# Two graph convolutions: the product with the low halves of the edge counts goes over at most four sources

## The chip, the cores and the metric

One Trainium2 chip, one core, one launch of one kernel. The metric is the device time of the program in microseconds; the median of several runs counts.

## What is computed

Four layers on a graph of 1250 nodes with 768 features and 20,000 edges (`src`, `dst`), each followed by a residual and a layer norm: graph attention, a plain graph convolution, a second attention, and a relational layer that ends in another graph convolution. The change touches the two convolutions. Each is, in the reference (the last one also adds its self loops in a line of its own):

```python
h = x @ W
msg = h[row] * norm[:, None]                      # norm = dinv[row] * dinv[col]
out = jax.ops.segment_sum(msg, col, num_segments=n) + b
x = _layernorm(x + out, axis=-1)
```

## The kernel before

Nodes lie in NT = 10 tiles of P = 128 (NP = 1280), features in D = 768 = 2 x HALF. The edges were turned earlier into a matrix of counts, `cnt` (16-bit integers; source in the partition, ten source tiles, 1280 targets), which holds how often each source points at each target, self loops included. A convolution is then a product of counts and rows: for each target tile, the sum over ten source tiles of counts (128 x 128) times g (128 x 768), where g is x @ W scaled by dinv.

To keep float32 accuracy with a matmul type that rounds its operands (fp32r), both sides are split: counts into `col` (rounded) and `col_lo` (count minus rounded), rows into `g` and `g_lo`. A target takes three products: `col` x `g`, `col` x `g_lo`, `col_lo` x `g`. Each is 2 halves of columns x 10 source tiles, so 60 matmuls of 384 columns, all on line L1636, into banks 2u and 2u+1 of PSUM (u alternates between targets).

Class `Convolution` stands for both: `conv1` (turn 0) behind the output projection of the first attention, `conv3` (turn 1) at the end of the program. Its engines run, in order:

- PE (`pe`): x @ W with the rows resident (L302, transposes L328), banks 4 to 7; then a loop over target pairs. A target waits for `s_cols` (its column), `s_emptied` (its banks read out), `s_g` (all of g_lo) and `s_collo` (its low column).
- ACT (`act`): reads x @ W out as `g` (L1602); then for each target `column` converts the target's counts to `col` (L1609), as soon as the target two before is done; and the square root of the layer norm (L418).
- DVE (`dve`): reads the same banks out as `g_lo` (L1647), then per target: read-out with dinv and bias (L1683), residual (L1686), the low column of the target two on (`low_column`, L1669), and the layer norm (L407 to L414).
- GpSimd stores rows (L1394), SP loads the residual's rows (L1593). At the end of conv1 all engines meet (`meet`).

The stage ahead of conv1, `dve_wout` and its companions, multiplies the three heads' output of the attention by `W_out`, in three parts l = 0, 1, 2 of ten tiles each: DVE splits the weights of the next part in tiles 6 to 9 (`split`, L364 and L365), reads a tile's product out (L1517) and makes the low half of a later tile's rows. When the last weights are split, GpSimd loads the first two tiles of x (L1539), and when PE opens part 2, SP loads its tiles (L224) and four pieces of the convolution's weights (L1459).

Of the kernel before, what the change touches and what calls it, by code (L numbers as in the profile page):

```python
# [19 lines left out]
P = 128  # L20
# [3 lines left out]
D = 768  # L24
# [14 lines left out]
NONE = -1.0e30  # L39
SLOPE = 0.2  # L40
EPS_LN = 1e-5
TINY = 1e-16
WORK = 5 * KC * D
WAYS = 8
# [34 lines left out]
def build(nc, a, out):  # L79
    ctx = ExitStack()  # L80
    with ctx:
# [1401 lines left out]
        def dve_wout(v, step):  # L1483

            def split(l, c):
                if c == 0:
                    v.wait_ge(W_OUT[l].w_in, W_OUT[l].b[W_OUT[l].pick] + 16 * KC)
                W_OUT[l].split_chunk(v, step, c, wplain[:, c * D:(c + 1) * D])

            for l in range(3):  # L1490
                d = W_OUT[l]
                v.sem_inc(d.emptied, 2)
                if l == 0:
                    split(0, 0)
                    d.low_rows(v, 0, 0)
                    for c in range(1, KC):
                        split(0, c)
                    d.low_rows(v, 0, 1)
                    v.wait_ge(s_root, 1)
                    step(v.reciprocal(dinv[:, :], dinv[:, :]))  # L1500
                    message_owners(v, step)
                else:
                    for j in range(2):
                        d.low_rows(v, 0, j)
                for j in range(NT):
                    z = z4[:, j, :]
                    if l == 1 and j == 6:
                        v.wait_ge(W_OUT[0].product, W_OUT[0].all_products)
                    if l == 0 and j == 6:
                        for u in range(2):  # L1510
                            v.wait_ge(att0.s_stored[u], 16 * (att0.H // 2))
                    for c in {6: (0, 1), 7: (2, 3), 8: (4,), 9: (5,)}.get(j, ()) if l < 2 else ():
                        split(l + 1, c)
                    if l == 0:
                        v.wait_ge(s_b4, 16 * NT)
                    v.wait_ge(d.product, d.b["product"] + j + 3)
                    step(v.tensor_tensor(halves(z), d.psum(j % 2), halves(z), ALU.add))  # L1517
                    v.sem_inc(d.emptied, 1)
                    if j + 2 < NT:
                        d.low_rows(v, (j + 2) // 2, j % 2)  # L1520
                    elif l == 2 and j == NT - 1:
                        v.sem_inc(conv1.dense.emptied, 2)
                        conv1.dense.low_rows(v, 0, 0)
                    if l == 2 and 3 <= j < 3 + KC:
                        c = j - 3
                        if c in (0, 4):
                            v.wait_ge(conv1.dense.w_in, conv1.dense.b[conv1.dense.pick] + 16 * (4 if c == 0 else KC))
                        conv1.dense.split_chunk(v, step, c, wplain[:, (c % 4) * D:(c % 4 + 1) * D])
                    if l == 2:
                        v.wait_ge(s_x4s[j % 2], 16 * (j // 2 + 1))  # L1530
                        step(v.scalar_tensor_tensor(z, z, 0.0, x4s[:, j % 2, :], ALU.max, ALU.add))
                        norm1.vector(v, step, z, j)
                        v.sem_inc(s_z4, 1)
# [14 lines left out]
                g.wait_ge(s_z4st[u], 16 * (NT // 2))  # L1548


        conv_sems = {n: sem("conv_" + n) for n in ("b_in", "g", "cols", "agg", "emptied", "ready", "w_split", "x_low", "g_high", "cols_low")}
        conv_sems.update(x_in=two("conv_x_in"), stored=two("conv_stored"))

        class Convolution:
            def __init__(self, turn, rows, ready, weight, bias, x_dram, out_dram):
                self.rows, self.ready = rows, ready
                self.bias, self.out_dram, self.n = bias, out_dram, turn
                at, beside = (2 * KC * D, 0) if turn == 0 else (0, 2 * KC * D)
                whi, wlo, glo = (wsplit[:, at:at + KC * D], wsplit[:, at + KC * D:at + 2 * KC * D], wsplit[:, beside:beside + NT * D])
                xhi, xlo = (xsplit[:, k * 2 * D:(k + 1) * 2 * D].rearrange("p (u n) -> p u n", u=2) for k in range(2))  # L1560
                xp, wp = Carve(xplain[:, :], NT * NP // 2 - 4 * D), Carve(wplain[:, :], KC * D)


                self.s_w = conv_sems["w_split"]
                xp(2 * D)
                self.dense = Dense("conv", [None], [weight], work[:, 3 * KC * D:4 * KC * D].rearrange("p (c n) -> p c n", c=KC),
                                   None, xp(2 * D).rearrange("p (u c n) -> p u c n", u=2, c=KC),
                                   split=(whi, wlo, xhi, xlo, (self.s_w, conv_sems["x_low"]), turn), resident=True, pieces=KC if turn == 0 else 1)

                self.col, self.col_lo = ([wsplit[:, at + (2 * k + u) * NP:at + (2 * k + u + 1) * NP].rearrange("p (s n) -> p s n", s=NT)  # L1570
                                          for u in range(2)] for k in range(2))
                self.g, self.g_lo = hsplit[:, 0:NT * D], glo
                self.brow = wp(D)
                self.xs = wp(2 * D).rearrange("p (u n) -> p u n", u=2)
                self.z = wp(2 * D).rearrange("p (u n) -> p u n", u=2)
                self.s_ghi, self.s_collo = conv_sems["g_high"], conv_sems["cols_low"]
                self.x_dram = x_dram

                self.x_in, self.stored = conv_sems["x_in"], conv_sems["stored"]
                self.s_b_in, self.s_g, self.s_cols, self.s_ready = (conv_sems[n] for n in ("b_in", "g", "cols", "ready"))  # L1580
                self.s_agg, self.s_emptied = conv_sems["agg"], conv_sems["emptied"]
                self.at = turn * NT
                self.at2 = turn * (NT + 2)
                self.norm = Norm()
# [10 lines left out]
            def act(self, act, step):  # L1595
# [11 lines left out]
                def column(j, u):  # L1607
                    act.wait_ge(self.s_agg, self.at2 + j + 1)
                    act.activation(self.col[u], cnt3[:, :, bass.ds(j * P, P)], ACT.Copy).then_inc(self.s_cols, 1)  # L1609

                for u in range(2):
                    column(u, u)
                with act.Fori(0, NT // 2 - 1) as i:
                    for u in range(2):
                        column(2 * (i + 1) + u, u)
                        self.norm.scalar(act, 2 * i + u)
                for u in range(2):
                    self.norm.scalar(act, NT - 2 + u)

            def pe(self, pe):  # L1620
                self.dense.multiply_resident(pe, self.rows, lambda j: self.ready(pe, j))
                pe.sem_inc(self.s_agg, 2)
                pe.wait_ge(self.s_ghi, self.at + NT)
                with pe.Fori(0, NT // 2) as i:
                    for u in range(2):
                        j = 2 * i + u
                        pe.wait_ge(self.s_cols, self.at + j + 1)
                        pe.wait_ge(self.s_emptied, self.at2 + j + 1)
                        for h in range(2):
                            for q, (x, g) in enumerate(((self.col, self.g), (self.col, self.g_lo), (self.col_lo, self.g))):  # L1630
                                if h == 0 and q == 1:
                                    pe.wait_ge(self.s_g, self.n + 1)
                                if h == 0 and q == 2:
                                    pe.wait_ge(self.s_collo, self.at + j + 1)
                                for s in range(NT):
                                    last = pe.matmul(ps[:, 2 * u + h, 0:HALF], x[u][:, s, :],  # L1636
                                                     g[:, s * D + h * HALF:s * D + (h + 1) * HALF],
                                                     start=(q == 0 and s == 0), stop=(q == 2 and s == NT - 1))
                        last.then_inc(self.s_agg, 1)

            def dve(self, v, step):
                v.sem_inc(self.s_emptied, 2)
# [20 lines left out]
                for u in range(2):  # L1663
                    low_g(NT - 2 + u, u)
                v.sem_inc(self.s_g, 1)

                def low_column(j, u):
                    v.wait_ge(self.s_cols, self.at + j + 1)
# [423 lines left out]
        sel8 = c8(SS * P).rearrange("p (u n) -> p u n", u=SS)  # L2092
        diff8 = c8(4 * P).rearrange("p (q u n) -> p q u n", q=2, u=2)
        local8 = drec[:, 400:400 + 2 * MT]
        s_g8 = [(s, 3 * 16 * (ET // WAYS)) for s in s_scat] + [(sem(f"message_tile_in{u}"), 0) for u in range(MS - WAYS)]
        s_idx8, s_sel8, s_sum8, s_add8 = (sem(n) for n in ("indices8", "selected8", "summed8", "added8"))

        def pool_sum(g, step):
# [228 lines left out]
```

## Time and profile before

| | |
|---|---|
| median of 3 runs | 3746.63 us (3745.41 to 3754.85) |
| profiled execution | 3749.89 us, span 3748.3 us |
| PE busy | 3469.4 us (93%) |
| DVE, ACT, GpSimd busy | 55%, 51%, 46% |
| granted TensorE clock, mean | 0.972 |
| L1636 (both convolutions) | 1200 matmuls, two stretches of 106 us |

Times in the profile count from the start of the span. A busy PE is one that has a matmul in flight; matmuls overlap, so the pace of a stream is read from the starts of its first and last, not from the duration of one.

### The profile page before, as it was taken

The numbers are of one execution on the slowest core, as the hardware profiler recorded it, in microseconds if no ns is written. First come the engines' busy times: TensorE is split into PE (matmuls) and PEld (weight loads), VectorE is DVE, ScalarE is ACT, GpSimd is POOL, SyncE is SP. The second block draws the span as 40 slices with busy tenths as digits, with TensorE's granted clock in tenths as the row PEclk, the third lists the DMA queues.
The fourth block names the chain that finished last, engine by engine and source line by source line (L and its number), as shares of the span: only waits on it lengthen the run. The fifth ranks groups of instructions, "written<-read, shape, count | busy, mean of one in ns | idle before, by whom it ended". The sixth has DMA issues, their size and how long they took to land.

```text
span 3748.3 us, 57680 instructions
## 1 busy us (share of the span) xinstructions
PE 3469.4 (93%) x17527; PEld 2855.9 (76%) x17543; DVE 2052.6 (55%) x2855; ACT 1903.1 (51%) x3178; POOL 1715.3 (46%) x1301
## 2 busy tenths in 40 slices
PE   8998869999979897599998999999999999989998
PEld 4654449999879897333335999999999999975598
DVE  8636788888433635899965433333333332027735
ACT  1117878888723221499992444444444444444421
POOL 6888888766300001477300444444444444447500
PEclk9999979999989998799999999999999999999999
DMA  3321123332232302311105777777777776569701
GB/s 112 92 73 25 39 41 89 85 87 71 81 123 93 109 30 89 112 43 42 36 24 195 211 222 227 224 229 218 208 221 226 223 225 177 150 215 316 257 9 66
DMA packets 324801, 497.93 MB, mean 133 GB/s; under 512 B 194739, under 2 KB 211146, under 8 KB 324676
## 3 DMA queue, kind: packets, MB, share of 16 engines
q0 software_dynamic: 57184, 174.13, 15.9%
q1 hardware_dynamic: 85412, 194.37, 15.6%
q10 hardware_dynamic: 182080, 127.88, 12.0%
q8 instruction: 65, 1.06, 0.1%
q14 instruction: 60, 0.49, 0.0%
HBM read 334.49 MB, written 123.88 MB: 122 GB/s over the span
## 4 chain that ended last, share of the span: by engine, by line
PE 46%; ACT 7%; DVE 2%; issue 2%; DMA 1%; SPq 0%; DVEq 0%; POOL 0%; ACTq 0%; POOLq 0%
PE ps L1996 32%; PE ps L2121 6%; ACT work L1341 4%; ACT ps L1332 3%; PE ps L1636 3%; PE ps L310 2%; PE ps L1984 2%; PE ps L302 2%; DVE work L1163 1%; PE ps L1278 1%; DVE work L1191 0%; ACT work L1351 0%; DMA ct<-x_d 0%; PE ps L328 0%; DMA work<-msg_d,drec 0%
## 5 line engine op out<-in xcount | busy, mean ns | idle before, releaser
L1996 PE MATMUL ps<-wsplit,xsplit 128*128 x6840 | 1212.9, 336 | 0.0
L1996 PEld LDWEIGHTS ps<-wsplit,xsplit 128*128 128x128 f32 x6840 | 1185.1, 188 | 0.2 <-issue 0.2
L1961 POOL TENSOR_TENSOR xsplit<-ct,xsplit 128x768 fp32r<-128x768 f32 x190 | 360.6, 1898 | 374.3 <-ACTq L2047 244.3
L1928 DVE CAST wsplit<-wplain 128x768 fp32r<-128x768 f32 x204 | 137.6, 674 | 678.7 <-PE ps L1996 660.7
L1341 ACT ACTIVATE work<-ps,work 128x418 f32<-128x418 f32 x720 | 438.4, 632 | 109.3 <-PE ps L1251 103.6
L1288 PE MATMUL ps<-hbuf,work 128*128 128x193 f32 x2400 | 455.8, 328 | 15.1 <-DVE work L1205 13.2
L1288 PEld LDWEIGHTS ps<-hbuf,work 128*128 128x128 f32 x2400 | 408.0, 190 | 43.1 <-issue 16.9
L1332 ACT ACTIVATE ps<-work,lr 128x418 f32<-128x418 f32 x720 | 432.0, 635 | 6.0 <-DMA work<-lrow_d 6.0
L1191 DVE SCALAR_TENSOR_TENSOR work<-work,cnt 128x1250 f32<-128x1250 f32 x240 | 349.5, 1456 | 133.8 <-ACT work L1341 132.3
L2052 ACT ACTIVATE ct<-ps,invs 128x768 f32<-128x768 f32 x190 | 171.6, 903 | 489.9 <-PE ps L1996 484.9
L1278 PE MATMUL ps<-work,hbuf 128*65 128x512 f32 x720 | 323.4, 532 | 37.6 <-DVE work L1191 35.9
L302 PE MATMUL ps<-wsplit,xsplit 128*128 128x384 f32 x1800 | 336.2, 345 | 12.8 <-DVE xsplit L373 11.6
L302 PEld LDWEIGHTS ps<-wsplit,xsplit 128*128 128x128 f32 x1800 | 321.4, 194 | 15.5 <-issue 12.6
L2169 DVE TENSOR_TENSOR hbuf<-ps,hbuf 128x768 f32 x166 | 158.9, 957 | 252.2 <-PE ps L2121 252.2
L837 POOL DMA_INDIRECT row_d<-hbuf x160 | 261.1, 1632 | 50.8 <-issue 48.5
L1251 PE MATMUL ps<-work 128*128 128x418 bf16 x720 | 247.7, 345 | 31.3 <-DMA work<-shift_d 27.0
L1385 POOL DMA_INDIRECT invs<-inv_d,relrec x190 | 219.5, 1156 | 117.2 <-issue 61.2
L837 POOL DMA_INDIRECT relrec_d<-work x160 | 248.2, 1551 | 49.0 <-issue 48.7
L1929 DVE TENSOR_TENSOR wsplit<-wplain,wsplit 128x768 fp32r<-128x768 f32 x204 | 255.3, 1252 | 7.1
L837 POOL DMA_INDIRECT dstrec_d<-work x160 | 216.4, 1353 | 66.3 <-issue 48.1
L2045 ACT ACTIVATE ct<-ct 128x1536 uint16<-128x1536 uint16 x95 | 186.2, 1960 | 107.8 <-DMA ct<-ct 56.7
L639 PE MATMUL ps<-work 128*128 128x384 f32 (+1 forms) x720 | 236.6, 489 | 0.6 <-ACT work L537 0.6
(241 smaller groups left out, 4353.6 us busy)
## 6 DMA issues: line engine op xcount, KB each, us to landing
wplain<-in_L_gnn_W_rel SPq DMA_DIRECT2D x34, 2304.0 KB, 10.6
msg_d<-ct ACTq DMA_DIRECT2D x190, 384.0 KB, 2.6
work<-lrow_d SPq DMA_DIRECT2D x47, 625.0 KB, 3.8
feat_d<-work ACTq DMA_DIRECT2D x30, 386.0 KB, 2.8
hbuf<-feat_d SPq DMA_DIRECT2D x60, 193.0 KB, 2.5
gat_d<-work POOLq DMA_DIRECT2D x12, 960.0 KB, 5.4
xplain<-gat_d SPq DMA_DIRECT2D x30, 384.0 KB, 3.2
wplain<-x_d SPq DMA_DIRECT2D x20, 384.0 KB, 3.1
```

What stands on the lines that cost most here:

```text
L302: last = pe.matmul(ps[:, 4 + 2 * u + h, 0:HALF], x[:, u, c * P:(c + 1) * P], w[:, c * D + h * HALF:c * D + (h + 1) * HALF], start=(q == 0 ...
L639: last = pe.matmul(ps[:, b, 0:n1 - n0], x1t[:, c, j * P:(j + 1) * P], w1[(l + 1) % 2][:, c, n0:n1], start=(c == 0), stop=(c == KC - 1))
L837: g.indirect_dma_start(out=(dstrec_d, relrec_d, row_d)[which], out_offset=bass.IndirectOffsetOnAxis((addr[:, 1, t:t + 1], addr[:, 0, t:t + ...
L1191: v.scalar_tensor_tensor(p[:, 0:N], p[:, 0:N], 1.0, cnt3[:, q % NT, 0:N], ALU.min, ALU.mult).then_inc(self.s_p, 1)
L1251: pe.matmul(ps[:, b, 0:c1 - c0], self.ones128, self.crow[h % 2][:, c0:c1], start=False, stop=True, skip_group_check=True).then_inc(self.s_ ...
L1278: last = pe.matmul(ps[0:C + 1, 3 + k, 0:n1 - n0], self.feat(h, s), p[:, n0:n1], start=(s == 0), stop=(s == NT - 1))
L1288: last = pe.matmul(ps[:, self.b0 + b, t * (C + 1):(t + 1) * (C + 1)], p[:, dt * P:(dt + 1) * P], self.feat(h, s), start=(s == 0 and t == 0 ...
L1332: act.activation(ps[:, b, 0:c1 - c0], self.Rb[h % 2][:, c0:c1], ACT.Relu, bias=lr[:, col:col + 1]).then_inc(self.s_relu, 1)
L1341: act.activation(self.p[q % 3][:, c0:c1], ps[:, b, 0:c1 - c0], ACT.Exp, bias=self.l2[:, col:col + 1], scale=1.0 - SLOPE)\
L1929: step(v.tensor_tensor(wlo7[:, at:at + D], w, whi7[:, at:at + D].bitcast(F32), ALU.subtract))
L1961: g.tensor_tensor(xlo7[:, k % XW, :], xt7[:, k % 2].rearrange("p c n -> p (c n)"), xhi7[:, k % XW, :].bitcast(F32), ALU.subtract).then_inc ...
L1996: last = pe.matmul(ps[:, 4 + 2 * (u % 2) + h, 0:HALF], x[:, u, c * P:(c + 1) * P], w[:, bass.ds(base + (c * D + h * HALF), HALF)], start=( ...
```

## The change

The third product of a target, `col_lo` x `g`, goes. A count is held exactly by its rounded half up to 4096, so `col_lo` is zero except for sources with more than `HEAVY` = 4096 edges, and 20,000 edges allow at most `HS` = 4 of these. In its place:

- Once per program: in part l = 1 of the stage ahead of conv1, DVE adds up the ten source tiles' counts to edges per source (`lr`), and compares them with 4096 (`heavy`). In conv1, PE multiplies `heavy` by a triangle of ones (`pe_heavy`), and DVE ranks the heavy sources and writes a 0/1 table of source by slot, `heavy_slots` (`dve_heavy`, eight small operations), in bf16.
- Once per convolution: PE multiplies the table by `g` (`heavy_rows`: 20 matmuls of 384 columns with four weight columns), and ACT copies the four rows out as `g_heavy`.
- Per target: PE multiplies the table by `col_lo` (ten bf16 matmuls of 128 columns with four weight columns, into bank 4 + u), ACT copies the 4 x 128 counts out as `a_heavy`, and PE adds `a_heavy` x `g_heavy` (two matmuls of 384 columns, contraction over four rows) to the target.

`col_lo` becomes bf16 and moves to another place. A target runs `col` x `g` for both halves, then the narrow products, then `col` x `g_lo`, then the last two; the first two targets stand ahead of the loop, and the first one holds `heavy_rows`. The later scatter stage takes other semaphores in place of eight of its own.

```diff
+HEAVY, HS = 4096, 4
...
+                    if l == 1:
+                        step(v.tensor_reduce(lr[:, j:j + 1], cnt3[:, j, :], AX, ALU.add))
+                    if l == 2 and j == 0:
+                        step(v.tensor_scalar(heavy, lr[:, 0:NT], float(HEAVY), None, ALU.is_gt))
+                        v.sem_inc(s_heavy, 1)
...
+        def pe_heavy(pe):
+            pe.wait_ge(s_heavy, 1)
+            pe.matmul(heavy_before, tri[:, :], heavy, start=True, stop=True).then_inc(s_rank, 1)
+
+        def dve_heavy(v, step):
+
+
+            v.wait_ge(s_rank, 1)
+            step(v.tensor_reduce(lr[:, 3 * NT:3 * NT + 1], heavy_before, AX, ALU.add))
+            step(v.tensor_tensor_scan(rank, heavy, heavy, 0.0, ALU.add, ALU.max))
+            step(v.scalar_tensor_tensor(rank, rank, lr[:, 3 * NT:3 * NT + 1], heavy, ALU.add, ALU.subtract))
+            for k in range(HS):
+                step(v.scalar_tensor_tensor(heavy_slots[:, :, k], rank, float(k), heavy, ALU.is_equal, ALU.mult))
...
+                def heavy_counts(j, u):
+                    act.wait_ge(self.s_ah, self.at + j + 1)
+                    act.activation(self.a_heavy[u], ps[0:HS, 4 + u, 0:P], ACT.Copy).then_inc(self.s_ahc, 1)
+
                 for u in range(2):
                     column(u, u)
+                act.wait_ge(self.s_gh, self.n + 1)
+                act.activation(halves(self.g_heavy), ps[0:HS, 6:8, 0:HALF], ACT.Copy).then_inc(self.s_ghc, 1)
+                heavy_counts(0, 0)
                 with act.Fori(0, NT // 2 - 1) as i:
                     for u in range(2):
                         column(2 * (i + 1) + u, u)
+                        heavy_counts(2 * i + u + 1, 1 - u)
                         self.norm.scalar(act, 2 * i + u)
...
+                def heavy_rows():
+
+
+                    pe.wait_ge(d.emptied, d.b["emptied"] + NT + 2)
+                    pe.wait_ge(self.s_slots, self.n + 1)
+                    for h in range(2):
+                        for s in range(NT):
+                            last = pe.matmul(ps[0:HS, 6 + h, 0:HALF], self.slots[:, s, :], self.g[:, s * D + h * HALF:s * D + (h + 1) * HALF],
+                                             start=(s == 0), stop=(s == NT - 1))
+                    last.then_inc(self.s_gh, 1)
+
+                def heavy_counts(j, u):
+                    pe.wait_ge(self.s_collo, self.at + j + 1)
+                    for s in range(NT):
+                        last = pe.matmul(ps[0:HS, 4 + u, 0:P], heavy_slots[:, s, :], self.col_lo[u][:, s, :], start=(s == 0), stop=(s == NT - 1))
+                    last.then_inc(self.s_ah, 1)
+
+                def target(j, u, first=False):
+                    pe.wait_ge(self.s_cols, self.at + j + 1)
+                    pe.wait_ge(self.s_emptied, self.at2 + j + 1)
+                    for q, g in enumerate((self.g, self.g_lo)):
+                        for h in range(2):
+                            for s in range(NT):
+                                pe.matmul(ps[:, 2 * u + h, 0:HALF], self.col[u][:, s, :], g[:, s * D + h * HALF:s * D + (h + 1) * HALF],
+                                          start=(q == 0 and s == 0), stop=False)
+                        if q == 0:
+                            if first:
+                                heavy_rows()
+                                pe.wait_ge(self.s_g, self.n + 1)
+                            heavy_counts(j, u)
+                    if first:
+                        pe.wait_ge(self.s_ghc, self.n + 1)
+                    pe.wait_ge(self.s_ahc, self.at + j + 1)
+                    for h in range(2):
+                        last = pe.matmul(ps[:, 2 * u + h, 0:HALF], self.a_heavy[u], self.g_heavy[:, h * HALF:(h + 1) * HALF], start=False, stop=True)
+                    last.then_inc(self.s_agg, 1)
+
+                d = self.dense
+                if self.n == 0:
+                    pe.wait_ge(d.emptied, d.b["emptied"] + NT + 1)
+                    pe_heavy(pe)
+                target(0, 0, True)
+                target(1, 1)
+                with pe.Fori(0, NT // 2 - 1) as i:
                     for u in range(2):
-                        j = 2 * i + u
-                        pe.wait_ge(self.s_cols, self.at + j + 1)
-                        pe.wait_ge(self.s_emptied, self.at2 + j + 1)
-                        for h in range(2):
-                            for q, (x, g) in enumerate(((self.col, self.g), (self.col, self.g_lo), (self.col_lo, self.g))):
...
+                        target(2 * (i + 1) + u, u)
...
                 v.sem_inc(self.s_g, 1)
+                if self.n == 0:
+                    dve_heavy(v, step)
+                v.tensor_copy(self.slots, heavy_slots).then_inc(self.s_slots, 1)
```

## Rows read from the trace of the kernel before

**Rows 1.** The page: its first line, and the chain that ended last by line.

```profile
span 3748.3 us, 57680 instructions
...
PE ps L1996 32%; PE ps L2121 6%; ACT work L1341 4%; ACT ps L1332 3%; PE ps L1636 3%; PE ps L310 2%; PE ps L1984 2%; PE ps L302 2%; DVE work L1163 1%; PE ps L1278 1%; DVE work L1191 0%; ACT work L1351 0%; DMA ct<-x_d 0%; PE ps L328 0%; DMA work<-msg_d,drec 0%
```

**Rows 2.** The chain in order of time, end of program: start us, us, what.

```profile
3632.31 105.87 PE ps L1636 x600
3738.21 1.03 DVE wplain L1683
```

**Rows 3.** Stretches: us, busy PE, PEld, DVE, ACT, POOL (x count), PEclk, DMA share, GB/s.

```profile
1300.00:1355.69 55.69, 53.54 (x322) 53.03 (x320) 15.87 (x16) 18.55 (x25) 0.00 (x0) 1.00 0.00 1
1355.69:1461.50 105.81, 105.81 (x600) 105.53 (x600) 51.91 (x82) 13.15 (x18) 4.87 (x9) 0.98 0.18 63
...
3632.30:3738.20 105.90, 105.86 (x600) 105.54 (x600) 51.93 (x82) 13.08 (x18) 4.94 (x9) 0.98 0.18 63
...
1568.00:1960.00 392.00, 353.27 (x1179) 122.43 (x1178) 348.32 (x486) 380.06 (x744) 195.63 (x168) 0.99 0.12 38
```

**Rows 4.** The same for L1636 alone, steady part: us, PE, PEld, PEclk, DMA, GB/s.

```profile
1368.00:1461.50 93.50, 93.50 (x540) 93.22 (x538) 1.00 0.20 72
```

**Rows 5.** Waits from 1355.6 to 1461.6: who waited for whom, total us, times, longest.

```profile
PE ps L1636 <- ACT wsplit L1609: 2.2, 1, 2.2
```

**Rows 6.** Short products: chain (transposes), PE in order of time, PEld by shape.

```profile
3568.56 0.66 PE ps L328 x6
...
1615.60 0.79 PE L1262 MATMUL ps<-ident,work 65*128 65x65 f32 x10
...
L1251 PEld LDWEIGHTS ps<-work 128*128 128x128 bf16 x720 | 70.0, 97 | 196.7 <-ACT ps L1332 143.7 <-DMA work<-shift_d 28.5 <-issue 19.0
```

**Rows 7.** One steady target in order of time; then groups by shape (busy us, mean ns).

```profile
1440.87 1.28 ACT L1609 ACTIVATE wsplit<-cnt 128x1280 fp32r x1 [4.71 <-PE ps L1636]
1440.89 1.02 DVE L1683 SCALAR_TENSOR_TENSOR wplain<-ps,dinv,wplain 128x768 f32<-128x768 f32 x1 [3.82 <-PE ps L1636]
...
1446.61 0.68 DVE L414 TENSOR_SCALAR wplain<-wplain,small 128x768 f32<-128x768 f32 x1
...
L1786 ACT ACTIVATE work<-ps 128x128 f32<-128x128 f32 x20 | 6.0, 302 | 0.0
...
L1669 DVE TENSOR_TENSOR wsplit<-cnt,wsplit 128x1280 fp32r<-128x1280 uint16 x8 | 11.8, 1490 | 1.1 <-ACT wsplit L1609 0.5 <-DVE wplain L1686 0.5
```

**Rows 8.** Stretches at conv1's first target (columns as rows 3); small operations elsewhere.

```profile
1355.70:1357.00 1.30, 1.30 (x4) 1.30 (x5) 1.22 (x1) 1.10 (x1) 0.00 (x0) 0.50 0.00 0
...
1359.00:1361.00 2.00, 2.00 (x12) 2.00 (x12) 0.00 (x0) 0.00 (x0) 0.00 (x0) 0.98 0.00 0
...
L607 PE MATMUL ps<-small,tri x4: 196/319/385, 14.8 to 77.6; 125*128 125x10 f32 x2, 125*128 125x34 f32 x2
...
L1177 DVE SCALAR_TENSOR_TENSOR work<-work 128x10 f32<-128x10 f32 x24 | 4.1, 170 | 0.8
```

**Rows 9.** The turn to part 2 ahead of conv1: order of time, then stretches.

```profile
1182.43 0.96 DVE L1517 TENSOR_TENSOR hbuf<-ps,hbuf 128x768 f32<-128x768 f32 x1 [1.20 <-PE ps L302]
...
1184.13 0.96 DVE L365 TENSOR_TENSOR wsplit<-wplain,wsplit 128x768 fp32r<-128x768 f32 x1
1185.81 1.12 POOL L1539 DMA_DIRECT2D wplain<-in_x  x2 [163.56 <-DVEq L366]
...
1188.71 0.32 SPq L224 DMA_DIRECT2D xplain<-gat_d  x1
1189.08 2.04 SPq L1459 DMA_DIRECT2D wplain<-in_L_gnn_W  x4
...
1198.11 1.11 PE L265 MATMUL ps<-ident,xplain 128*128 128x128 f32 x4 [4.34 <-DMA xplain<-gat_d]
...
1185.80:1188.70 2.90, 2.83 (x17) 2.51 (x15) 0.03 (x1) 0.00 (x0) 1.12 (x2) 1.00 0.57 186
1188.70:1192.20 3.50, 0.00 (x0) 0.00 (x0) 0.93 (x1) 0.00 (x0) 0.00 (x0) 0.95 0.88 281
```

More of the change, by code:

```diff
@@ L41 @@
 EPS_LN = 1e-5
+HEAVY, HS = 4096, 4
+assert E < (HS + 1) * HEAVY
 TINY = 1e-16
@@ L1548, in pool_wout @@
                 g.wait_ge(s_z4st[u], 16 * (NT // 2))
-        conv_sems = {n: sem("conv_" + n) for n in ("b_in", "g", "cols", "agg", "emptied", "ready", "w_split", "x_low", "g_high", "cols_low")}
+        heavy, rank = lr[:, NT:2 * NT], lr[:, 2 * NT:3 * NT]
+        heavy_slots = small[:, 20:20 + NT * HS // 2].bitcast(BF16).rearrange("p (s k) -> p s k", k=HS)
+        heavy_before = ps[:, 5, 0:NT]
+        s_heavy, s_rank = sem("heavy_sources_marked"), sem("heavy_sources_before")
+        def pe_heavy(pe):
[8 more added lines that the diff above has]
+                step(v.scalar_tensor_tensor(heavy_slots[:, :, k], rank, float(k), heavy, ALU.is_equal, ALU.mult))
+        conv_sems = {n: sem("conv_" + n) for n in ("slots", "heavy_rows", "heavy_rows_copied", "heavy_counts", "heavy_counts_copied",
+                                                   "b_in", "g", "cols", "agg", "emptied", "ready", "w_split", "x_low", "g_high", "cols_low")}
         conv_sems.update(x_in=two("conv_x_in"), stored=two("conv_stored"))
@@ L1568, in __init__ @@
                                    split=(whi, wlo, xhi, xlo, (self.s_w, conv_sems["x_low"]), turn), resident=True, pieces=KC if turn == 0 else 1)
-                self.col, self.col_lo = ([wsplit[:, at + (2 * k + u) * NP:at + (2 * k + u + 1) * NP].rearrange("p (s n) -> p s n", s=NT)
-                                          for u in range(2)] for k in range(2))
+                self.col = [wsplit[:, at + u * NP:at + (u + 1) * NP].rearrange("p (s n) -> p s n", s=NT) for u in range(2)]
+                lo = xplain[:, 0:NP].bitcast(BF16)
+                self.col_lo = [lo[:, u * NP:(u + 1) * NP].rearrange("p (s n) -> p s n", s=NT) for u in range(2)]
+                hs = beside + NT * D
+                self.slots = wsplit[:, hs:hs + NT * HS].rearrange("p (s k) -> p s k", k=HS)
+                hs += NT * HS
+                self.g_heavy = wsplit[0:HS, hs:hs + D]
+                hs += D
+                self.a_heavy = [wsplit[0:HS, hs + u * P:hs + (u + 1) * P] for u in range(2)]
+                self.s_slots, self.s_gh, self.s_ghc, self.s_ah, self.s_ahc = (
+                    conv_sems[n] for n in ("slots", "heavy_rows", "heavy_rows_copied", "heavy_counts", "heavy_counts_copied"))
                 self.g, self.g_lo = hsplit[:, 0:NT * D], glo
@@ L1615, in act @@
                         column(2 * (i + 1) + u, u)
+                        heavy_counts(2 * i + u + 1, 1 - u)
                         self.norm.scalar(act, 2 * i + u)
+                heavy_counts(NT - 1, 1)
                 for u in range(2):
@@ L1623, in pe @@
                 pe.wait_ge(self.s_ghi, self.at + NT)
-                with pe.Fori(0, NT // 2) as i:
-                    for u in range(2):
-                        j = 2 * i + u
-                        pe.wait_ge(self.s_cols, self.at + j + 1)
-                        pe.wait_ge(self.s_emptied, self.at2 + j + 1)
-                        for h in range(2):
-                            for q, (x, g) in enumerate(((self.col, self.g), (self.col, self.g_lo), (self.col_lo, self.g))):
[L1631 to L1639, printed above, removed]
+                def heavy_rows():
[6 more added lines that the diff above has]
+                    last.then_inc(self.s_gh, 1)
@@ L2094, in build @@
         local8 = drec[:, 400:400 + 2 * MT]
-        s_g8 = [(s, 3 * 16 * (ET // WAYS)) for s in s_scat] + [(sem(f"message_tile_in{u}"), 0) for u in range(MS - WAYS)]
+        s_g8 = [(s, 3 * 16 * (ET // WAYS)) for s in s_scat] + [(s, 16 * len(range(u, RT, GW))) for u, s in enumerate(s_gath)]
+        s_g8 += [(s, 16 * (NT // 2)) for s in s_x4s + s_z4st]
+        assert len(s_g8) == MS
         s_idx8, s_sel8, s_sum8, s_add8 = (sem(n) for n in ("indices8", "selected8", "summed8", "added8"))
```

## Prediction

> **What bounds the kernel now.** The page comes first: 3748.3 us of span, and a chain of waits that is PE for nearly half of it, 3% on line L1636 [rows 1], the matmul of the two convolutions. The chain in order of time shows where that lies: from 3632.31 to 3738.18 it is one unbroken piece of 600 matmuls on L1636, and behind it only the read-out, the normalisation and the last store follow [rows 2]. So the second convolution ends the program, and PE sets its pace. The chain doesn't reach back to the first convolution; for that one the table of stretches is read. From 1355.69 to 1461.50 PE is busy for all 105.81 us, with 600 matmuls, as in the second [rows 3], while DVE is busy for half of that and ACT for an eighth. Each convolution is thus PE-bound, and a microsecond off its matmuls is a microsecond off the end, as long as nothing else takes 7.9 us per target.
>
> In the steady stretch 540 products take 93.50 us [rows 4]: **0.1731 us per product**, 60 products or 10.39 us per target. Only 2.2 us of PE's waiting touch L1636, before the first target, for ACT's first column [rows 5].
>
> **The change part by part.** *Removed*: the third product, 20 of the 60 of each target, 20 targets: 400 x 0.1731 = **69.3 us**.
>
> *Added on PE in every target*: ten bf16 products with four weight columns that stream 128 columns, and two products of the usual width with four rows of contraction. The two cost what the others cost, 0.1731 us: 40 x 0.1731 = **6.9 us**. For the narrow ones no row exists. From below, a third of 0.1731 us is 0.058 us. The nearest row by width is the group of ten 65-column products in 0.79 us, whose last one ends 0.23 us after its start: (0.79 - 0.23) / 9 = 0.062 us between starts, load included [rows 6]. From above, six transposes of 128 columns in 0.66 us are 0.110 us each, in f32 [rows 6]. I take 0.060, near the first two, since the row with the most similar number of columns is f32 and the new operands are half as wide: 200 x 0.060 = **12.0 us**, between 11.6 and 22.
>
> *Added on PE once per convolution*: the sums of the heavy rows, 2 x 10 products of the usual width: 40 x 0.1731 = **6.9 us** in all. They wait for the last read-out of the product banks and for the copy of the table. Both lie behind the last low half on DVE; in the first convolution the table is made there too: eight small operations at 0.17 us [rows 8] with the gaps, some 2 us. The heavy sums come after 20 products, the first of which run at the lower clock (below), so 4.8 us after the start: hidden. If that cover were gone, 2 us once. The small matmul that counts the heavy sources of earlier partitions takes about 0.4 us [rows 8] and fits into the 2.2 us in which PE waits for ACT's first column [rows 3, 5].
>
> *Net on PE*: 69.3 - 6.9 - 12.0 - 6.9 = **43.5 us** less. A target then takes 40 x 0.1731 + 0.60 + 0.35 = 7.87 us.
>
> *New waits.* PE waits in each target for DVE's low column before the narrow products, as before, and for ACT's copy of the narrow result before the last two. Behind that wait only the next target's products are queued. Between the narrow products and that wait stand 20 products, 3.46 us. ACT's copy of four partitions by 128 is bounded by its copy of 128 by 128, 0.30 us [rows 7]. In ACT's queue it stands behind the column of the next target, which follows the previous target's end by 1.3 us, when the narrow products are still 2 us off, and behind a square root that was due a target earlier. So it is late by nothing, with over 2 us to spare.
>
> *DVE and ACT at the faster pace.* DVE's work on one target goes from 1440.89 to 1447.29, 6.4 us with its gaps [rows 7], against 7.87 us: 1.5 us are left. ACT's column ends 1.3 us after the target that frees it [rows 7]. Neither becomes late; the store and the row load have two targets of time each.
>
> *Moved into the output product's stage.* DVE sums a row of 1280 counts before each of ten read-outs. The nearest row, 1280 elements of the same counts, is 1.49 us [rows 7]; I take 1.5. Most of them fall into DVE's idle time before a read-out. In the last two tiles they delay the last weight split, which ended at 1185.09: the first finds 1.20 us of idle [rows 9] and costs 0.3, the second costs 1.5, together 1.8 us. The split is what GpSimd's two x loads of 384 KB wait for; they were issued at 1185.81, before SP's loads at 1188.71 and 1189.08 [rows 9]. In the stretch before 1188.70 they moved 186 GB/s, and after it the DMA engines are 88% busy at 281 GB/s while PE stands still, and PE's second wait in this place ends on such a load at 1198.11 [rows 9]. If 1.8 us of that early traffic moves behind 1188.70, it costs 1.8 x 186 / 281 = **1.2 us** there; between 0 (the engines still have gaps) and 2.5.
>
> The Trainium skill ("Trainium Kernel Development and Optimization", section Key Constraints) says that transfers issued from SP's, ACT's and GpSimd's queues all run on the same 16 DMA engines and interleave; that speaks for the 1.2 us, and without it the sum would be 1.2 us lower.
>
> *Sum.* 43.5 - 1.2 = **42.3 us**. From the profiled execution, 3749.9 us (span 3748.3), that is 3707.6; from the median of the runs, 3746.63, it is **3704.3 us**.
>
> **The rivals.**
> *The narrow products are paced by their weight loads.* Each has a load of its own. The bf16 load of 128 columns takes 0.097 us by itself [rows 6], and a pair that doesn't overlap can't be quicker than that; the transposes at 0.110 us are such short pairs. Against it: the 65-column pairs at 0.062. At 0.097 the gain is 200 x 0.037 = 7.4 us less, 3711.7; at 0.110 it is 10 less, 3714.3. Chance 0.13.
> The Trainium skill ("TensorE: Matmul & The Clock Gate", section Back-to-back issue gap) gives about 81 ns for a sustained stream of load and 128-column matmul; by that the time would be 4.2 us above my sum, between it and this rival. No row here shows it.
>
> *The clock comes back later.* PE idles 2.2 us before the first target [rows 5]; the granted clock is then 0.50, the lower level (1.2 GHz), and is 0.98 again in the stretch from 1359 [rows 8], some 3.3 us later. If the heavy sums, which fill four columns of the array, also run at the lower level, they take twice as long: 2 x 3.46 = 6.9 us, 3711.2. Chance 0.07.
>
> *PE waits for ACT or DVE in each target.* If the copy came 0.7 us late in each (ACT held behind a late square root, because DVE's 6.4 us per target grew), 20 x 0.7 = 14 us: 3718.3. Chance 0.05.
>
> *Slower: the granted clock falls inside every target.* If after the narrow products the clock went to the lower level for them, the 20 low products and the closing two, that work, 0.60 + 3.46 + 0.35 = 4.41 us, would take twice as long: 20 x 4.41 = 88.2 us more, 3792.5. It turns slower than before once more than 42.3 / 20 = 2.1 us of each target run at the lower level. For it: the fall after 2.2 us of pause [rows 5, 8]. Against it: with transposes of 128 columns in every tile the clock is 1.00, and through the 65-column products of the attention it is 0.99 [rows 3]. Chance 0.04.
>
> **How the numbers follow.** Forecast 0.69 (3700 to 3709), weight loads 0.13, late clock 0.07, ACT or DVE 0.05, clock in every target 0.04, and 0.02 that two of the small losses meet and leave less than 0.3%. About 0.3%, 11 us, is what a measurement can tell from no change. The range takes in the forecast with its bounds, the weight loads and the late clock: 3699 to 3716. Faster 0.94, same 0.02, slower 0.04.
>
> **What would show it.** L1636's place after: the steady stretch at 7.9 us per target, the narrow group at 0.6 us, no idle of PE before the closing two products, heavy sums at 3.5 us with a granted clock near 1, DVE idle before its read-out down from 4 us to about 1.5. The stretch between 1188.7 and 1198.1 longer by about 1 us. A group of ten narrow products over 0.9 us, PE waiting on ACT, or a granted clock below 0.95 in the steady stretch would make it wrong.

## The result, and the profile after

| | before | after |
|---|---|---|
| first comparison, median | 3745.64 us (5 runs) | 3725.97 us (5 runs) |
| ratio, 95% interval | | 0.9933, 0.9919 to 0.9946 |
| second comparison, another chip job | 3749.56 us (11 runs) | 3721.75 us (6 runs) |
| ratio, 95% interval | | 0.9924, 0.9903 to 0.9946 |
| profiled execution, span | 3748.3 us | 3731.8 us |
| each convolution, first target to last read-out | 105.9 us | 90.7 us |
| one target, steady | 10.40 us | 8.55 us |

The kernel is faster by 20 to 28 us, and not by the 42.3 of the forecast. Where the two profiled executions differ, stretch by stretch: +7.6 us up to the first product of the output projection, which the change doesn't touch; +4.6 from there to the first convolution; -15.2 in it; +1.8 between the convolutions; -15.3 in the second; 0 behind it. The sum is -16.5, the difference of the spans. The two convolutions give 30.5 us, where the sum on PE had 43.5. (In the second pair of profiles, below, they give 30.4. The stretch between the convolutions is 1.7 us longer there too, but in the thirteen profiles of this case it lies anywhere between 2170.3 and 2175.0 us, so that this is due to the change isn't shown.)

The chain of waits of the second convolution, in order of time (start us, us, what), answers to [rows 2]; L1693 is the line of the wide products now, L1677 the heavy rows, L1684 the narrow products, L1704 the closing two:

```profile
3631.08 5.28 PE ps L1693 x20
3636.36 3.47 PE ps L1677 x20
3639.83 0.65 PE ps L1684 x10
3640.48 3.67 PE ps L1693 x20
3644.15 0.55 PE ps L1704 x2
3644.70 3.69 PE ps L1693 x20
...
3721.71 1.03 DVE wplain L1762
```

The chain is still PE from end to end. The heavy rows run at the old pace, 3.47 / 20 = 0.173 us. But 20 wide products take 3.69 and 3.67 us in place of 3.46, and the closing two 0.55 in place of 0.35. One target of the first convolution in order of time (start us, us, engine, line, operation, tiles, shape, count, idle before it) shows why:

```profile
1390.05 3.44 PEld L1693 LDWEIGHTS ps<-hsplit,wsplit 128*128 128x128 f32 x20 [0.25 <-issue]
1390.05 3.76 PE L1693 MATMUL ps<-hsplit,wsplit 128*128 128x384 f32 x20
1390.16 1.02 DVE L1762 SCALAR_TENSOR_TENSOR wplain<-ps,dinv,wplain 128x768 f32<-128x768 f32 x1 [2.18 <-PE ps L1704]
...
1393.74 0.53 PEld L1684 LDWEIGHTS ps<-xplain,small 128*4 128x4 bf16 x10 [0.25 <-issue]
1393.74 0.72 PE L1684 MATMUL ps<-xplain,small 128*4 128x128 bf16 x10
1394.39 3.74 PE L1693 MATMUL ps<-wsplit 128*128 128x384 f32 x20
1394.50 0.27 ACT L1649 ACTIVATE wsplit<-ps 4x128 fp32r<-4x128 f32 x1 [2.97 <-PE ps L1684]
...
1398.06 0.29 PEld L1704 LDWEIGHTS ps<-wsplit 4*128 4x128 f32 x2 [0.25 <-issue]
1398.06 0.61 PE L1704 MATMUL ps<-wsplit 4*128 4x384 f32 x2
```

The first weight load of a group (PEld) starts in the same instant as the group's first matmul, after 0.25 us in which no load ran. Inside a stream the load of the next product runs while the current one streams; here it isn't drawn ahead and nothing hides it. Such a place is called an opening below; there is one at the start of each wide group, of the narrow group and of the closing one. The starts of single matmuls give the price: from the last of one group to the first of the next 262 to 269 ns in place of 173, and to the second again 279 to 282 (between the two closing products too); behind the narrow products 149 in place of 55, then 279. That is about 0.1 us for each opening and 0.1 more where the first load has 128 columns: 0.10 (narrow) + 0.20 (low) + 0.20 (closing) + 0.20 (next target) = 0.7 us per target, and 7.87 + 0.7 = 8.57. The waits of the steady part of the first convolution (who waited for whom, total us, times, longest), which answer to [rows 5], hold it too:

```profile
PEld ps L1693 <- issue: 2.3, 9, 0.3
PEld ps L1704 <- issue: 2.2, 9, 0.3
PEld ps L1684 <- issue: 2.2, 9, 0.2
```

Nine targets, nine openings on each of these lines (the opening behind the narrow products, 149 ns in place of 55, has no row of its own), and no engine or transfer that PE waits for.

### The profile page after: what moved, and what is told of

Its sections match the earlier page's. It is cut to its first block, busy times and chain, and to the rows that moved or that the text cites. A ratio compares the mean times of both kernels' runs of the same rounds, so it can differ in the third digit from the quotient of the medians.

```text
span 3731.8 us, 57523 instructions
## 1 busy us (share of the span) xinstructions
PE 3446.5 (92%) x17424; PEld 2809.5 (75%) x17425; DVE 2067.8 (55%) x2875; ACT 1910.8 (51%) x3200; POOL 1722.0 (46%) x1301
## 4 chain that ended last, share of the span: by engine, by line
PE 46%; ACT 7%; DVE 2%; issue 2%; DMA 1%; SPq 0%; POOL 0%; DVEq 0%; ACTq 0%; POOLq 0%
PE ps L2075 32%; PE ps L2202 6%; ACT work L1343 4%; ACT ps L1334 3%; PE ps L1693 2%; PE ps L312 2%; PE ps L2063 2%; PE ps L304 2%; DVE work L1165 1%; PE ps L1280 1%; DVE work L1193 0%; ACT work L1353 0%; DMA ct<-x_d 0%; PE ps L330 0%; DMA work<-msg_d,drec 0%
## 5 line engine op out<-in xcount | busy, mean ns | idle before, releaser
L839 POOL DMA_INDIRECT dstrec_d<-work x160 | 224.9, 1405 | 66.3 <-issue 48.4
```

Of the source, the lines that this page charges most:

```text
L839: g.indirect_dma_start(out=(dstrec_d, relrec_d, row_d)[which], out_offset=bass.IndirectOffsetOnAxis((addr[:, 1, t:t + 1], addr[:, 0, t:t + ...
```

## The experiments

The high products of a target are `col` x `g`, the low ones `col` x `g_lo`; both are wide. Targets are measured from the start of one group of high products to that of the next, in the steady part.

**What opens the loads.** Three accounts: a load that carries a semaphore wait can't be drawn ahead; a change of operand type or row count opens it; or the array is divided differently for the group. First the waits stay and the shapes change. The closing products over 128 rows:

```diff
-                self.a_heavy = [wsplit[0:HS, hs + u * P:hs + (u + 1) * P] for u in range(2)]
+                self.a_heavy = [wsplit[0:ROWS, hs + u * P:hs + (u + 1) * P] for u in range(2)]   # ROWS = P
...
+                step(v.tensor_scalar(self.zeros, iota[0:ROWS, 0:D + 2 * P], 0.0, None, ALU.mult))
```

> Edit to the changed kernel: the two closing products of a target contract over 128 rows, of which 124 are zero, not over four; all waits stay, DVE writes the zeros once per convolution (about 1 us behind its last low half). Theory (the change of type or row count): the four long starts around the closing products (268, 281, 262, 279 ns) become 173, about 0.4 us per target less: 8.55 us become 8.15. Rival (the wait on the load): still 8.55, since the same loads carry the same waits.

PE in order of time, one target:

```profile
1391.84 3.64 PE L1695 MATMUL ps<-hsplit,wsplit 128*128 128x384 f32 x20
...
1399.63 0.52 PE L1706 MATMUL ps<-wsplit 128*128 128x384 f32 x2
1399.98 2.25 PE L1695 MATMUL ps<-hsplit,wsplit 128*128 128x384 f32 x12
```

From 1391.84 to 1399.98 it is 8.14 us. The closing two take 0.35, as the sum had them, and of the openings before them and behind them nothing is left (174 to 180 ns between starts), with the same waits on the same loads. The wait is not the cause. (One execution, 3727.62 us beside 3746.17 for the kernel before.)

The same edit with 32 rows, and then with 65:

> Edit to the changed kernel: the closing products contract over 32 rows, 28 of them zero. Theory (any change of the number of rows opens the load): 8.55 us per target, as with four rows. Rival (only a load of very few rows, inside one quarter of the rows, is slow): 8.15 to 8.35.

```profile
1375.96 3.76 PE L1695 MATMUL ps<-hsplit,wsplit 128*128 128x384 f32 x20
...
1384.51 1.68 PE L1695 MATMUL ps<-hsplit,wsplit 128*128 128x384 f32 x8
```

> Edit to the changed kernel: the closing products contract over 65 rows, 61 of them zero. Theory A (the division of the array into strips of rows opens the loads; 65 rows need the whole of it, as the products over 65 rows in the attention, which showed no opening): 8.15 us per target, as with 128 rows. Theory C (any other number of rows than the neighbours' opens them): 8.55 us, as with four and with 32.

```profile
1381.58 3.67 PE L1695 MATMUL ps<-hsplit,wsplit 128*128 128x384 f32 x20
...
1389.76 3.67 PE L1695 MATMUL ps<-hsplit,wsplit 128*128 128x384 f32 x20
```

With 32 rows 8.55 us, as with four. With 65 rows 8.18 us, as with 128 within 0.04. So not every other number of rows opens the loads: 65 rows are as good as 128, 32 as bad as four. (64 rows were not run.)

The narrow products in fp32r:

```diff
-                        last = pe.matmul(ps[0:HS, 4 + u, 0:P], heavy_slots[:, s, :], self.col_lo[u][:, s, :], ...
+                        last = pe.matmul(ps[0:HS, 4 + u, 0:P], self.slots[:, s, :], self.col_lo[u][:, s, :], ...
```

> Edit to the changed kernel: the ten narrow products of a target take the table and the low column in fp32r, as all their neighbours, not in bf16; all waits stay. Theory (a change of operand type or of the number of contraction rows between two neighbouring matmuls lets the next weight load stand open): the opening of the narrow group (268 ns in place of 173) and that of the low products (149 in place of 55, then 280) vanish, about 0.3 us per target: 8.55 us per target become 8.25. Rival (a load that carries a semaphore wait can't be drawn ahead in this order): nothing changes, 8.55 us. Rival (fp32r is slower on 128 columns): the narrow group itself grows from 0.56 us to 1 us or more.

```profile
1374.38 3.76 PE L1692 MATMUL ps<-hsplit,wsplit 128*128 128x384 f32 x20
1377.97 0.77 PE L1683 MATMUL ps<-wsplit 128*4 128x128 f32 x10
...
1382.77 0.97 PE L1692 MATMUL ps<-hsplit,wsplit 128*128 128x384 f32 x4
```

8.39 us per target, 0.17 less and not 0.30: the opening of the narrow group is gone, fp32r costs 0.060 us per narrow product in place of 0.056, and the first full load behind them is still not wholly hidden by a product that short. By this run alone the operand type could be the cause. So the bf16 products were run with 128 weight columns:

```diff
-                        last = pe.matmul(ps[0:HS, 4 + u, 0:P], heavy_slots[:, s, :], self.col_lo[u][:, s, :], ...
+                        last = pe.matmul(ps[:, 4 + u, 0:P], wide_flat[:, HS * s:HS * s + P], self.col_lo[u][:, s, :], ...
```

> Edit to the changed kernel: the narrow products stay in bf16, but load 128 weight columns (the four of the table and 124 that follow in memory, whose results nobody reads); DVE writes the wider table behind its last low half, some 0.6 us. Theory A (the array is used as a narrow strip of columns by the bf16 product with four columns, as a full one by fp32r, and the change of this division opens the loads): the openings vanish, 8.55 us per target become 8.25 to 8.35. Theory B (bf16 next to fp32r is what opens them): 8.55 us, as with four columns.

```profile
1376.69 3.76 PE L1694 MATMUL ps<-hsplit,wsplit 128*128 128x384 f32 x20
1380.29 0.73 PE L1685 MATMUL ps<-xplain 128*128 128x128 bf16 x10
...
1385.03 3.76 PE L1694 MATMUL ps<-hsplit,wsplit 128*128 128x384 f32 x20
```

8.34 us, with bf16 beside fp32r: more weights, less time. The first narrow product now starts 177 to 179 ns after the last high one, where it was 268. The type alone isn't what opens the loads; four columns in bf16 are, and four in fp32r are not. The changed kernel has a control of its own for that: its heavy rows, four columns in fp32r, start 174 to 175 ns after the last wide product, and the bf16 products behind them open at 268.

The changed kernel and these five edits fit one account: a group that uses a strip of the array (four or 32 rows of contraction in fp32r; four columns in bf16) next to one that uses the whole of it. For rows it rests on four numbers of them, for columns on two widths, four and 128; none between was run. The Trainium skill ("TensorEngine Tiling (Array Packing)", section Key Properties) states that changing the tiling mode, and not just the tile, drains TensorE. These rows agree in that the stream breaks at each such change, for about 0.1 us; whether the engine runs empty there they can't show, since the ends of matmuls are modelled. Its section on tiling modes has strips of 32 and 64 rows and the full 128; that 65 rows behave as 128 agrees with that. That a four-column product in fp32r counts as the whole array is what these runs show; the sections cited don't say it.

**Does each change cost that?** The narrow products in two groups of five, the second without a wait, between the halves of the low products; then the same in fp32r. (Both ran before the products with 128 weight columns, so the expectation still names the operand type.)

> Edit to the changed kernel: the ten bf16 narrow products of a target stand in two groups of five, the second between the two halves of the low products; the second group carries no wait, and nothing is added. Theory (each change of operand type between neighbouring matmuls opens a weight load): one more change there and back costs 0.095 + 0.095 + 0.106 us, about 0.3 us per target: 8.55 us become 8.85. Rival (only a load with a semaphore wait opens): 8.55 us, since no wait is added.

> The same two groups of five, with the narrow products in fp32r: control without a change of operand type. Theory: 8.39 us per target, as with one group in fp32r, plus at most the 0.05 us by which a full load isn't hidden behind one narrow product: 8.39 to 8.45. Rival (the split itself costs, by the change of width or the order of banks): 8.65 or more.

```profile
1383.42 3.76 PE L1697 MATMUL ps<-hsplit,wsplit 128*128 128x384 f32 x20
1387.11 0.44 PE L1685 MATMUL ps<-xplain,small 128*4 128x128 bf16 x5
1387.48 2.03 PE L1697 MATMUL ps<-wsplit 128*128 128x384 f32 x10
1389.44 0.44 PE L1685 MATMUL ps<-xplain,small 128*4 128x128 bf16 x5
...
1392.31 0.97 PE L1697 MATMUL ps<-hsplit,wsplit 128*128 128x384 f32 x4
```

8.89 us in bf16, 0.34 more for one more change there and back, and no wait was added. The control in fp32r:

```profile
1374.09 3.76 PE L1696 MATMUL ps<-hsplit,wsplit 128*128 128x384 f32 x20
...
1382.51 0.79 PE L1696 MATMUL ps<-hsplit,wsplit 128*128 128x384 f32 x3
```

8.42 us, 0.03 over one group. Each change has its price, and the split as such next to none.

**The turn to part 2 of the output projection.** The ten sums of counts moved to tiles in which DVE has idle time:

```diff
-                    if l == 1:
-                        step(v.tensor_reduce(lr[:, j:j + 1], cnt3[:, j, :], AX, ALU.add))
+                    for s in (range(3) if j == 0 else (j + 2,) if j < 6 else ()) if l == 1 else (8, 9) if l == 2 and j == 0 else ():
+                        step(v.tensor_reduce(lr[:, s:s + 1], cnt3[:, s, :], AX, ALU.add))
```

> Edit to the changed kernel: the ten sums of counts per source leave the tiles in which DVE splits weights: three stand in tile 0 of part 1, one each in tiles 1 to 5, two in part 2 ahead of its first read-out. Theory (the sums delay the last weight split and with it the x loads, which then meet SP's loads): PE's two pauses at the turn to part 2, 6.7 and 3.2 us, become 3.6 and 4.3 as before, about 2 us less; the targets stay at 8.55 us. Rival (that stretch only varies from run to run): the pauses stay near 9.9 us in sum, or differ without regard to when the x loads are issued.

The changed kernel (GpSimd's x loads, SP's loads, PE's two waits), then the moved sums:

```profile
1197.17 1.12 POOL L1546 DMA_DIRECT2D wplain<-in_x  x2 [167.33 <-DVEq L368]
...
1198.34 2.40 SPq L1461 DMA_DIRECT2D wplain<-in_L_gnn_W  x4
1204.64 1.54 PE L267 MATMUL ps<-ident,xplain 128*128 128x128 f32 x6 [6.74 <-DMA xplain<-gat_d]
1209.35 1.54 PE L267 MATMUL ps<-ident,xplain 128*128 128x128 f32 x6 [3.17 <-DMA xplain<-gat_d]
```

```profile
1192.20 1.13 POOL L1546 DMA_DIRECT2D wplain<-in_x  x2 [163.87 <-DVEq L368]
1195.46 2.05 SPq L1461 DMA_DIRECT2D wplain<-in_L_gnn_W  x4
1198.23 1.54 PE L267 MATMUL ps<-ident,xplain 128*128 128x128 f32 x6 [3.21 <-DMA xplain<-gat_d]
1204.03 1.54 PE L267 MATMUL ps<-ident,xplain 128*128 128x128 f32 x6 [4.26 <-DMA xplain<-gat_d]
```

The x loads go 1.2 us ahead of SP's with the change and 3.3 us ahead without the delay, as before [rows 9]. The first pause grows with it (6.74 here, 6.29 in the fp32r control above, 4.6 to 5.0 in the seven other executions with the sums in their place), but the second shrinks (3.2 to 3.4). In sum the two pauses are 9.91, 9.73 and seven times 7.76 to 8.29 us with the sums in place, 7.47 and 8.13 with them moved, and 7.93 and 7.88 in the kernel before. The delay is there; its price is 0.1 to 0.2 us in the mean of those seven, and about 2 us in two of nine. Why these two paid more was not found.

**The stages ahead of it.**

> The changed kernel as it is, once more. Theory (what the stages ahead of the change take differs from execution to execution, since the scatters of edge records through GpSimd's queue do): the first product of the output projection starts anywhere between 1019 and 1037 us, and the time differs with it; the targets take 8.55 us each, and both convolutions together are 30.4 us shorter than before. Rival (the change makes the earlier stages later): the first product starts at 1031 us or later again, while the kernel before stays near 1024.

> The kernel before as it is, once more, for its profile. Theory (the earlier stages vary by themselves): the first product of the output projection starts between 1019 and 1037 us, not just at 1024; targets 10.40 us, and 331 to 334 us from that first product to the first target of the first convolution. Rival (the earlier stages are later only with the change): 1024 again, within 2 us.

The first matmul of the output projection (last two numbers of a line's times: first and last start), the changed kernel again, and the kernel before again:

```profile
L304 PE MATMUL ps<-wsplit,xsplit x1800: 331/334/669, 1025.0 to 3618.7; 128*128 128x384 f32 x180
```

```profile
L302 PE MATMUL ps<-wsplit,xsplit x1800: 331/334/669, 1022.4 to 3629.6; 128*128 128x384 f32 x180
```

In the first profile of the changed kernel it starts at 1031.7, and in the nine other kernels, none of which touches anything ahead of it, between 1019.1 and 1036.8. The first profile's 7.6 us is there already when the scatter of edge records on GpSimd's queue ends; the changed kernel, then the one before:

```profile
L839 POOL DMA_INDIRECT dstrec_d<-work x160: 1170/1177/11855, 26.3 to 298.4; - x160
```

```profile
L837 POOL DMA_INDIRECT dstrec_d<-work x160: 1170/1177/11786, 26.3 to 289.9; - x160
```

The last of the same 160 instructions starts 8.5 us later. The kernel before was profiled only twice, and 1024.1 and 1022.4 lie within the 2 us that the rival gave it: that it varies as much is not shown by its profiles. The changed kernel's second profile, at 1025.0, does speak against the other rival, that it always starts at 1031 or later. The times can be worked back: from that first matmul to the end it is 3748.2 - 1022.4 = 2725.8 us before and 3722.0 - 1025.0 = 2697.0 after, and the time stands 1.6 us over the span. So the medians of the second comparison put the first matmul at 3749.56 - 1.6 - 2725.8 = 1022 and 3721.75 - 1.6 - 2697.0 = 1023 us. With the profiles and medians of the first comparison the same working gives 1020 and 1024 us. So the earlier stages are the same for both within a few us, which is all that this working can tell, and a single profile differs from that by up to 14 us.

**All three mended.** Narrow products in fp32r, closing products over 128 rows, sums moved:

> Three edits to the changed kernel together: narrow products in fp32r, closing products over 128 rows, the sums of counts in the tiles of part 1 and 2 in which DVE has idle time. Theory (the openings add up): 8.55 - 0.17 - 0.41 = 7.98 us per target, 331.5 us from the first product of the output projection to the first convolution, so some 11 us less in the targets and up to 4 less ahead of them: a ratio of 0.990 to 0.991 to the kernel before on one chip, and 10 to 14 us under the changed kernel. Rival (DVE becomes the bound: its work on a target takes 6.4 us and a store and a load must come in): targets stop at 8.2 us or more and PE waits for DVE.

```profile
1387.36 3.64 PE L1694 MATMUL ps<-hsplit,wsplit 128*128 128x384 f32 x20
...
1395.34 0.86 PE L1694 MATMUL ps<-hsplit,wsplit 128*128 128x384 f32 x4
```

7.98 us per target, just the two savings added, and nothing waits for DVE. The median is 3709.31 us (6 runs) beside 3749.56 for the kernel before (11 runs): a ratio of 0.9891 (0.9871 to 0.9911), and 12.4 us under the changed kernel in the same job. This version beats both kernels. Its convolutions take 85.1 us each where the kernel before takes 105.8 to 105.9, some 41.5 us less in both together: without the openings, nearly all of the 43.5 us of the sum is there. The stretch from the first product of the output projection to the first convolution is 333.4 us in it, not 331.5; it is 333.4 and 333.5 in the second profiles of the changed kernel and of the one before too, so that part of the expectation was read from one execution.

## Why the prediction was right or wrong

**Right: what bounds, and what hides.** The convolutions stayed PE-bound to the last read-out. DVE is idle for about 2 us before each read-out, where 1.5 had been left to it; ACT's copy takes 0.27 us and is done 3 us before PE needs it; the table and the heavy sums lie under the first products. PE waits for none of them.

**Right: the removed products and the narrow ones.** Products keep 0.173 us, as the heavy rows show. A narrow product takes (0.72 - 0.22) / 9 = 0.056 us, with 0.060 forecast. The rival that paced it by its weight load, at 0.097 or 0.110, falls; so does the 81 ns that the Trainium skill ("TensorE: Matmul & The Clock Gate", section Back-to-back issue gap) gives for such a stream.

**Wrong: "The two cost what the others cost, 0.1731 us".** The closing two cost 0.55 us in place of 0.35, and the groups on either side of a strip of the array pay with them: 8.55 us per target where the sum had 7.87. The term that was missing is four changes of the array's division per target, 0.68 us x 20 = 13.6 us, against the 13.0 by which the convolutions fell short of 43.5. The step priced each group by the pace inside a stream and gave the change between groups no price at all. Its nearest rows were poor neighbours for products of four: 65 rows [rows 6] behave as the whole array, as the closing products over 65 rows show. A better row stood in the trace of the kernel before and wasn't read. In an attention, six products over one row follow two that use the whole array (order of time, as above):

```profile
1540.84 0.38 PE L997 MATMUL ps<-ident,lr 128*120 128x128 f32 x2
1541.15 0.29 PEld L1316 LDWEIGHTS ps<-ident,ones 1*128 1x128 f32 x2 [0.17 <-issue]
1541.15 3.28 PE L1316 MATMUL ps<-ident,ones 1*128 1x512 f32 x6
```

From the last product over 128 rows to the first over one it is 202 ns between starts, where the pace was 110, and to the second 534, where the pace of the rest is 429 (203 and 533 in that kernel's second profile): 0.09 and 0.1 us, the price that the convolutions pay. The range had the same hole: its bounds were bounds of the narrow product alone. Of the signs that were to show the forecast, the one that failed is the steady stretch, 8.55 us per target and not 7.9.

**Wrong in size: the turn to part 2.** The mechanism came about as described (the x loads 2.1 us closer to SP's, 1.8 forecast). The 1.2 us lies between what was measured, 0.1 to 0.2 in seven executions of nine and about 2 in two.

**The clock.** Neither rival came. At the first target the rows answer to [rows 8]: the granted clock is at the lower level in the first products and back before the heavy rows, and it is 1.00 through the steady part.

```profile
1367.90:1371.90 4.00, 4.00 (x15) 4.00 (x16) 3.68 (x10) 1.10 (x1) 0.00 (x0) 0.60 0.00 0
...
1373.06:1376.60 3.54, 3.54 (x21) 1.60 (x19) 0.00 (x0) 0.00 (x0) 0.00 (x0) 1.00 0.00 0
1381.50:1458.40 76.90, 76.90 (x469) 69.17 (x468) 49.05 (x80) 14.34 (x26) 4.86 (x9) 1.00 0.25 87
```

The fall doesn't always come. In two of the 22 convolutions of the profiles with the change (the first with 65 closing rows, the second with the narrow products in fp32r), behind the same pause of 2.2 us, the granted clock stays at 1.00 and the first 20 products take 3.6 and 3.5 us; in the other twenty they take 5.0 to 5.2. That is 1.5 us once per convolution which can differ from execution to execution; the steady time per target is free of it.

**What no step had: how much one profile differs from the next.** The sum was set against one profiled execution and carried to the median. The medians of two comparisons are 19.7 and 27.8 us apart from before, for the same two kernels; the convolutions' 30.5 us is the sturdier number, and it lies at the edge of the first interval and inside the second. Even the full 43.5 us would have been read through the 8 us by which the two comparisons differ.

## What to carry to other kernels

A group of matmuls that is small in rows or columns is priced by its stream, by the change into it and by the change out of it: here 0.1 us for each change and 0.1 more for a first load of 128 columns. Zeros that fill a short contraction up to the whole array cost nothing in the stream and saved 0.4 us per target. And a stretch of a profile between two of its own landmarks measures a change of this size; the whole time, with stages in front that wander by more than ten microseconds, takes many runs to do so.

## What the runs showed of the hardware that was not expected

- A weight load is drawn ahead across a semaphore wait (174 ns between starts at the closing products over 128 rows), but not across what fits a change between the whole array and a strip of it: 262 to 282 ns in place of 173.
- 65 rows of contraction are as the whole array (8.18 us per target), 32 as four (8.55).
- Four weight columns open the load in bf16 and don't in fp32r: 268 ns against 173 at the start of the group.
- More weights can be quicker: ten bf16 products with 128 weight columns in place of four took 0.22 us off each target.
